# Token tile 6 searches the gathered best chunk instead of its whole row of score sums

## The edit

`SEARCHED`, the number of tiles that take the gathered-chunk path, goes from 6 to 7. Tile 6 now stores its sums to a DRAM tensor of its own (8 more stores), its best chunk is gathered, and the position is found in that chunk within tile 7. Its two whole searches are gone; tile 7 keeps its own. On GpSimd the loop now treats all tiles up to 6 alike: the gather of tile 6's pair moves from the end of its own iteration into that of tile 7, and what follows it (products, index, own row, first) moves behind the loop, with the gather of tile 7's pair between tile 6's products and its index. On VectorE tile 6's dot product moves from chunk 5 of tile 7 to a place after tile 7's search. TensorE's and ScalarE's programs are unchanged.

```diff
--- before.py
+++ after.py
@@ -58,7 +58,7 @@
 MID = CHUNKS[NCH // 2][0]
 NKG = -(-PAIRS // HALF)
 LOWEST = -3.0e38
-SEARCHED = NT - 2
+SEARCHED = NT - 1
 STEP = CHUNKS[1][1] - CHUNKS[1][0]
 LEAD = 5
 FAR = 16384.0
@@ -540,23 +540,17 @@
             for i in range(1, NT):
                 if i >= 2:
                     products_of(i - 2)
-                if i - 1 < SEARCHED:
-                    gather_chunk(i - 1)
-                else:
-                    products_of(i - 1)
+                gather_chunk(i - 1)
                 if i >= 2:
                     index_of(i - 2)
                     own_row(i - 2)
-                if i - 1 < SEARCHED:
-                    gather_pair(i - 1)
-                else:
-                    index_of(i - 1)
+                gather_pair(i - 1)
                 if i >= 2:
                     first_of(i - 2)
-                if i == NT - 1:
-                    own_row(i - 1)
-                if i >= SEARCHED:
-                    gather_pair(i)
+            products_of(NT - 2)
+            gather_pair(NT - 1)
+            index_of(NT - 2)
+            own_row(NT - 2)
             first_of(NT - 2)
             pool.memset(kd_blk[:].bitcast(F32), 0.0)
 
@@ -901,8 +895,6 @@
                         dve.wait_ge(s_scu, m + 1)
                         link(dve.max(best8[:, b2, 0, :], best[:, b2, 1, :]))
                         dve.max_index(at8[:, b2, 0, :], best8[:, b2, 0, :], m_all[b2][:, 0:MID]).then_inc(s_idx, 1)
-                    if c == 5 and i > SEARCHED:
-                        dot_of(i - 1)
                     if c == 6 and i >= 2:
                         hits_of(i - 2)
                     if i == 0 and c == 5:
@@ -925,6 +917,7 @@
                                                   in1=at8[:, b2, 0, 0:1], op0=ALU.add, op1=ALU.subtract))
                     dve.scalar_tensor_tensor(out=at[:, b2:b2 + 1], in0=apart[:], scalar=later[:, 0:1],
                                              in1=at8[:, b2, 0, 0:1], op0=ALU.mult, op1=ALU.add).then_inc(s_at, 1)
+            dot_of(NT - 2)
             hits_of(NT - 2)
 
             i, b2 = NT - 1, (NT - 1) % 2
```

## The computation

```python
qp = jnp.einsum('bld,ed->ble', q, Wq)            # q: layernorm of x, 1 x 1024 x 128
scores = jnp.einsum('bld,bmd->blm', qp, kv)      # kv: 1 x 6404 x 128
idx = jnp.argmax(scores, axis=-1)
mem = jnp.take_along_axis(kv, idx[..., None], axis=1)
mkv = jnp.einsum('bld,ed->ble', mem, Wkv)
...
attn = jax.nn.softmax(logits, axis=-1)
```

## Baseline

| | |
|---|---|
| median of 3 runs | 341.89 us |
| time of the profiled execution | 342.29 us |
| its span in the trace | 340.5 us |
| TensorE busy | 300.6 us, 88% |
| VectorE busy | 191.9 us, 56% |
| ScalarE busy | 152.8 us, 45% |
| GpSimd busy | 79.0 us, 23% |
| mean granted TensorE clock | 0.968 |

### One profiled run, no edit

One profiled execution on the slowest core, in us unless ns is written; L12 is line 12 of the kernel. 1 busy time (PEld: TensorE's weight loads), 2 busy tenths in 40 slices (PEclk: granted clock), 3 DMA queues, 4 the chain that ended last, 5 costly groups with the idle time before them and its releaser, 6 DMA issues.

```text
span 340.5 us, 5269 instructions
## 1 busy us (share of the span) xinstructions
PE 300.6 (88%) x1781; PEld 212.0 (62%) x1781; DVE 191.9 (56%) x652; ACT 152.8 (45%) x328; POOL 79.0 (23%) x162
## 2 busy tenths in 40 slices
PE   6899978999987766869999999999989998878994
PEld 2688968999986323546666665564434443357993
DVE  4584454766888778896778877220111205815443
ACT  1665532554542003555675766877313311035640
POOL 4872134555545422000000000100005000153100
PEclk9999997999997998997999999999999997899999
DMA  7999645556300000000000000100001000021002
GB/s 241 361 352 323 203 154 154 202 205 222 88 24 10 15 9 18 1 4 0 4 4 1 6 0 3 36 2 2 0 2 37 0 0 2 0 47 17 15 3 62
DMA packets 18459, 24.09 MB, mean 71 GB/s; under 512 B 2120, under 2 KB 14986, under 8 KB 18426
## 3 DMA queue, kind: packets, MB, share of 16 engines
q1 hardware_dynamic: 16836, 20.39, 17.8%
q0 software_dynamic: 1184, 3.14, 4.0%
q10 hardware_dynamic: 406, 0.16, 0.2%
HBM read 12.62 MB, written 10.93 MB: 69 GB/s over the span
## 4 chain that ended last, share of the span: by engine, by line
PE 56%; DVE 15%; DMA 10%; issue 8%; POOL 5%; ACT 4%; SPq 1%; POOLq 0%; DVEq 0%; ACTq 0%
PE ps L1370 8%; PE ps L1475 7%; PE ps L1419 7%; PE ps L1451 5%; PE ps L1593 3%; PE ps L1318 3%; DMA pair<-in_ctx_dram,at 3%; PE ps L1320 3%; PE ps L1319 3%; PE ps L1599 2%; PE ps L1622 2%; DMA kd_blk<-m_rows,chunk_row 2%; PE ps L1365 2%; DVE kv_nat L1034 2%; DMA kv_nat<-in_ctx_dram 2%
## 5 line engine op out<-in xcount | busy, mean ns | idle before, releaser
L759 ACT ACTIVATE kv_nat<-ps 128x512 f32<-128x512 f32 x96 | 52.2, 596 | 26.5 <-PE ps L1475 26.3
L1318 PE MATMUL ps<-shared,q_hi 128*128 128x400 f32 (+1 forms) x128 | 47.3, 369 | 2.3 <-DVE best L893 1.5
L667 ACT ACTIVATE gain<-ps 128x400 f32<-128x400 f32 (+1 forms) x64 | 32.4, 506 | 33.3 <-PE ps L1320 32.9
L893 DVE CUSTOM_DVE_ANT_0 kv_nat<-ps,gain 128x400 f32<-128x400 f32 (+1 forms) x64 | 36.0, 572 | 19.5 <-PE ps L1320 17.2
L1319 PE MATMUL ps<-shared,q_hi 128*128 128x400 f32 (+1 forms) x128 | 45.1, 353 | 0.0
L1320 PE MATMUL ps<-shared,q_lo 128*128 128x400 f32 (+1 forms) x128 | 45.1, 352 | 0.0
L1046 DVE TENSOR_REDUCE mx<-ps 128x2 f32<-128x768 f32 x42 | 38.9, 953 | 7.0 <-PE ps L1451 6.2
L1475 PE MATMUL ps<-q_rows,k_blk 128*128 128x256 f32 x192 | 35.7, 303 | 0.0
L1475 PEld LDWEIGHTS ps<-q_rows,k_blk 128*128 128x128 f32 x192 | 29.1, 195 | 5.3 <-ACT kv_nat L759 4.6
L1419 PE MATMUL ps<-kv_nat,v_ext 128*32 128x256 f32 x384 | 31.1, 396 | 0.2 <-ACT kv_nat L759 0.2
L579 POOL TENSOR_TENSOR rstd<-var_eps,minus_half 128x4 f32<-128x4 f32 x2 | 2.1, 1033 | 123.9 <-DVE var_eps L1077 123.9
(11 more groups left out here) (288 smaller groups left out, 489.2 us busy)
## 6 DMA issues: line engine op xcount, KB each, us to landing
m_rows<-kv_nat SPq DMA_DIRECT2D x48, 201.0 KB, 2.6
kv_nat<-in_ctx_dram SPq DMA_DIRECT2D x5, 640.0 KB, 9.5
ew_sb<-in_L_ffn_eW_dram SPq DMA_DIRECT2D x1, 2048.0 KB, 13.1
rw_sb<-in_L_ffn_rW_dram SPq DMA_DIRECT2D x1, 1024.0 KB, 7.3
x_sb<-in_x_dram SPq DMA_DIRECT2D x2, 256.0 KB, 3.4
xn_rows<-xn SPq DMA_DIRECT2D x2, 256.0 KB, 2.3
out_dram<-fin SPq DMA_DIRECT2D x4, 128.0 KB, 1.9
rw_sb<-in_L_ffn_rW_dram SPq DMA_DIRECT2D x1, 256.0 KB, 6.6
```

Of the source, the lines that this page charges most:

```text
L667: act.activation(gain[:, m % 3, 0:end - start], ps[:, b:b + end - start], ACT.Relu).then_inc(s_rl, 1)
L759: act.activation(probs[:, u % 2, b * HB:(b + 1) * HB, :], bank(4 + n % 2), ACT.Exp, scale=SCALE).then_inc(s_ex, 1)
L893: dve.tensor_tensor_reduce(out=m_all[b2][:, start:end], in0=ps[:, b:b + end - start], in1=gain[:, m % 3, 0:end - start], scale=1.0, scalar ...
L1318: pe.matmul(o, q_h, hi, start=True, stop=False)
```

## Expected

Between about 90 and 120 us TensorE sets the pace until VectorE's searches and GpSimd's order hold it up. Weighing 0.4 us gained at full clock against 1.9 us for slow fillers adds 0.8 to 341.9: 342.7 us, range 340.7 to 344.7.

## Measured

| | before | after |
|---|---|---|
| median of 20 runs | 342.45 us (339.77 to 345.89) | 344.94 us (342.34 to 347.23) |
| time of the profiled execution | 342.29 us | 345.81 us |
| its span | 340.5 us | 344.0 us |
| mean granted TensorE clock | 0.968 | 0.955 |

What follows compares the result with a forecast made beforehand.

Steps and rivals of the forecast that it cites:

- tile 7's index comes earlier: VectorE's pair index of tile 7: ready about 3.3 us earlier, at 109.5 instead of just before 112.88.
- tile 6's chain becomes late: Tile 6's dot product follows tile 7's index, GpSimd issues tile 7's gather first; tile 6's diagonal comes at about 112.1.
- the fillers and the clock give the gain back: TensorE before tile 7's index row: about 9 of 22 fillers at half speed add 1.9 us; step 1 to 1.5 late.
- case at full clock: TensorE's 22 fillers take 4.91 us behind tile 6's diagonal; VectorE's step starts near 118.0, 0.4 us gained.
- The way to slower: Clock low for all fillers, about 9.4 us from 112.2; step near 122.4, kernel 345.8 us; slower by over 1%: 0.12.
- The extra stores fit beside tile 7's products: Tile 6's store, chunk gather and short search, replacing two searches of 1.90 us each, should fit beside tile 7's products.

## Afterwards

### Why the kernel became slower, and where the prediction was right and where not

Here "index" is VectorE's result that names tile 7's winning pair, from which GpSimd's gather starts; "own" is VectorE's first step that needs tile 7's index row, the row in which TensorE lays out the indices of the tile; the "end of tile 5" is VectorE's reading of that tile's last chunk.

The main cause: the change leaves TensorE idle for 7.21 us before tile 6's index row, the granted clock falls to 0.50, and the 22 filler products that stand in its queue between the index rows of tiles 6 and 7 then take 7.70 us instead of 4.91. Tile 7's row, and with it the list of context rows, waits for their end. From the end of tile 5 to own it took 32.34 us before the change and 34.83 us after it, 2.49 us more. With the idle time filled by 22 more fillers, so that the old 22 ran at full clock, the same stretch took 31.67 us and the kernel 341.84 us beside 343.01 us for the kernel before, where the change itself had a ratio of 1.0063 (344.94 us beside 342.45 us).

The forecast was a kernel slower by 0.8 us (342.7 us, from 340.7 to 344.7), starting from 341.89 us. The change cost 2.2 us by the ratio. Counted from 341.89 us that gives 344.0 us, inside the range; the median of the 20 runs, 344.94 us, lies 0.24 us above its upper end, as the kernel before also took 342.45 us in its 20 runs.

- **That tile 7's index comes earlier was right.** The forecast was about 3.3 us; from the end of tile 5 it came 3.74 us earlier (22.50 us instead of 26.24), and with the extra stores alone it did not move (26.22). Both searches of tile 6 were gone, and the 2.22 us for which TensorE had waited for tile 5's diagonal did not come back.
- **That tile 6's chain becomes late was right.** The gather of tile 7's pair was issued at 110.40 us, and the diagonal of tile 6 was done at 113.12 us (112.48 + 0.64). Taken from the end of tile 5 that is 25.7 us; the forecast of 112.1 us stood 26.0 us behind it. With the fillers ahead of tile 6's row and the memset moved, so that neither stood in the way, own still came 7.94 us after tile 7's index instead of 6.10: 1.84 us are the price of that chain. The prediction looked for this price only in TensorE's queue. Most of it is paid on VectorE, where the comparisons for tile 6 stand ahead of the work on tile 7's pair. In the changed kernel they wait 2.81 us for tile 6's diagonal and 0.84 us for GpSimd's step on its row:

```profile
113.14 1.01 DVE L856 TENSOR_SCALAR_CACHE_REDUCE junk<-id_row,idxf 128x768 bf16<-128x768 f32 x1 [2.81 <-POOL diag L522]
...
114.99 0.35 DVE L859 TENSOR_SCALAR_CACHE_REDUCE junk<-own,idxf 128x128 bf16<-128x128 f32 x1 [0.84 <-POOL own L529]
...
115.27 0.29 DVE L925 TENSOR_TENSOR pair<-pair 128x128 f32<-128x128 f32 x1
```

In the kernel before, the same work waited for nothing but its own gather:

```profile
115.74 0.29 DVE L932 TENSOR_TENSOR pair<-pair 128x128 f32<-128x128 f32 x1 [1.94 <-DMA pair<-in_ctx_dram,at]
```

That is 5.36 us after the index instead of 3.36. With neither fillers nor memset in the way it was 5.09 us, so 1.73 of the 1.84 us arise here. In the changed kernel itself this was hidden, as the fillers ended later still.
- **That the fillers and the clock give the gain back was right; the term was too small.** The prediction counted 9 of 22 fillers at half speed, 1.9 us, and weighed this against a case at full clock that gained 0.4 us, which left 0.8 us. The case at full clock was about right: with 22 more fillers in the idle time own came 0.67 us earlier than before, counted from the end of tile 5 (31.67 instead of 32.34). But the changed kernel did not run in it, and the half clock cost 3.16 us (34.83 - 31.67), of which 2.79 on the fillers (7.70 - 4.91). The weight loads of the fillers in the changed kernel (timeline of TensorE's loads) show how many were slow:

```profile
118.61 0.15 PEld L1272 LDWEIGHTS ps<-all_b 128*128 128x128 bf16 x1 [0.28 <-issue]
119.04 0.15 PEld L1272 LDWEIGHTS ps<-all_b 128*128 128x128 bf16 x1 [0.28 <-issue]
119.46 1.65 PEld L1272 LDWEIGHTS ps<-all_b 128*128 128x128 bf16 x8 [0.28 <-issue]
```

One load every 0.43 us up to 119.04, then 8 in 1.65 us, 0.21 each: 14 of the 22 ran at the lower clock, and 14 x 0.43 + 8 x 0.21 = 7.7 us. The Trainium skill, "TensorE: Matmul & The Clock Gate", section "Wait — 56ns, not 53.3ns?", gives 426.7 ns from start to start for 512 columns in the cold state and 215.7 ns in the warm one; this trace agrees with both.

- **The way to slower, all 22 fillers at half clock and 345.8 us, did not happen.** Eight were at full clock. Own did come at 122.24 us, near that case's mark of 122.4, but in an execution that had reached the end of tile 5 1.27 us later than before; without this it would be 120.97, against about 119.5 to 120 for nine slow fillers.
- **The extra stores fit beside tile 7's products, as the prediction had it.** With them alone the kernel took 342.74 us, ratio 0.9989 (0.9967 to 1.0011).
- **What the prediction did not have** is GpSimd's memset, which the change moved onto tile 7's diagonal. VectorE's instruction for the diagonal lasted from 116.72 to 118.17 us, 1.2 us longer than without the memset beside it. In the changed kernel this cost nothing, since the fillers ended only at 121.6 us; with the fillers moved ahead of tile 6's row it was the next limit, 9.05 us from index to own, and 7.94 us once the memset was moved too. That the forecast did not suffer from it is luck: the memset happened to run in the shadow of the fillers.

So the 6.23 us lost behind tile 7's index divide, by the runs, into 3.22 us for the half clock (12.33 to 9.11), 1.11 us for the memset (9.05 to 7.94) or, in the memset's shadow, the fillers at full clock, and 1.84 us for tile 6's chain (7.94 to 6.10); the sum is 6.17, and the remaining 0.06 is the difference between two of the runs (9.11 and 9.05). 3.74 us were gained against it. Single executions move by several microseconds (342.34 to 347.23 us), so these parts are read within the traces, one execution of each kernel; the medians bear out the sign of the first alone. The 20 executions of the changed kernel fit the same cause, without proving it, as the mean does not say where the clock was low: the 8 with a mean granted clock of 0.966 or more have a median of 343.9 us, the 8 below 0.958 one of 345.9 us. Why tile 5 ended 1.27 us later in the one profiled execution stays open; it is not needed for the balance, and one kernel with the whole change reached that point at 85.22 us, earlier than the kernel before (86.14).

### What to carry to other kernels

Making one engine's step earlier also makes an idle time elsewhere: ask what TensorE does in it, and what stands in its queue behind it. Filler products that keep the clock up do better in the idle time that would lower it than between two rows of the critical chain: here the same 22 took 4.91 us at full clock or 7.70 after 7.21 us of idling, and in the second case they were the wait. Moving them is no cure for the next gap, though: with all 22 ahead, TensorE then idled 4.11 us and the clock was 0.50 behind that. And when a chain is reordered, look in each engine's program at what now stands ahead of the critical step, and at what another engine now does beside it: the memset ran beside steps that it did not disturb before, and beside the diagonal after.

### What the runs showed of the hardware

GpSimd's memset of 2048 columns (1.80 us) held up one kind of VectorE instruction and not another of the same size. The tensor_scalar that writes the 128x128 diagonal took 1.45 us and ended with the memset, and took 0.29 us when the memset stood elsewhere. In the kernel before, the memset ran from 114.80 to 116.60 us:

```profile
114.80 1.80 POOL L561 MEMSET kd_blk<- 128x2048 f32 x1
```

The tensor_tensor on 128x128 numbers at 115.74 us (its line stands above) and the next one took 0.29 us each beside it:

```profile
116.06 0.29 DVE L933 TENSOR_TENSOR pair<-pair,q_nat 128x128 f32<-128x128 f32 x1
```

In the changed kernel a 128x1 operation at 116.53 us ran in 0.16 us beside the same memset. The Trainium skill, "SBUF — State Buffer", section "Who interferes with whom", says that a tensor_scalar can use the port pair that VectorE shares with GpSimd, and that whoever starts first then holds it for the whole instruction. The trace agrees for the diagonal, 1.45 us against 0.29.

The clock fell late and came back late. In the changed kernel TensorE stopped at about 106.1 us, the stretch from 106 to 110 still shows a granted clock of 0.91, and the products from 113.36 us on ran at the lower one until about 119.5 us. The fillers behind the idle time ran at the lower clock themselves; those issued 1.10 us into it (at 107.03 us, 22 in 4.91 us) did not.
